# A wider first half of the aggregation matmuls in a graph convolution on one core

**Profile.** The page is one execution under the profiler, slowest core; times in us unless marked ns, Lnnn a source line. Parts: engine busy times, 40 slices in busy tenths (PEclk is TensorE's granted clock), DMA queues, the critical chain, the costliest instruction groups (busy, mean ns, idle before and its releaser), DMA issues.

```text
span 719.1 us, 10843 instructions
## 1 busy us (share of the span) xinstructions
PE 599.2 (83%) x3141; PEld 506.6 (70%) x3141; DVE 368.5 (51%) x1041; ACT 101.9 (14%) x286; POOL 408.6 (57%) x424
## 2 busy tenths in 40 slices
PE   7548979679979797967897786979797978899797
PEld 6537867567868586856786675868585867788686
DVE  6437456455436544545563455455464455445375
ACT  5443111001111011101111010111110111011010
POOL 7364566665556656656555656566666566555600
PEclk8777587685677667968577877587785588556799
DMA  8471111111111111111111111111111111111100
GB/s 226 123 193 31 31 51 40 44 51 36 40 51 38 42 44 44 44 51 40 40 47 40 44 41 43 47 44 39 49 44 40 47 40 44 44 40 40 51 4 15
DMA packets 25005, 37.08 MB, mean 52 GB/s; under 512 B 7213, under 2 KB 17581, under 8 KB 24757
## 3 DMA queue, kind: packets, MB, share of 16 engines
q0 software_dynamic: 13312, 27.30, 14.6%
q1 hardware_dynamic: 11685, 9.69, 5.0%
HBM read 33.49 MB, written 3.47 MB: 51 GB/s over the span
## 4 chain that ended last, share of the span: by engine, by line
PE 58%; another core or an unknown queue 30%; issue 5%; ACT 4%; DVE 1%; ACTq 0%; DVEq 0%
PE w_ps L770 17%; PE fc_ps L765 15%; PE agg_ps L825 11%; PE agg_ps L821 10%; ACT h_sb L414 2%; PE flush_ps L804 1%; PE win_ps L804 1%; ACT xn L374 1%; PE agg_ps L724 1%; ACT idx_now L362 1%; PE w_ps L724 1%; PE flush_ps L799 1%; PE fc_ps L713 0%; DVE agg L262 0%
## 5 line engine op out<-in xcount | busy, mean ns | idle before, releaser
L341 POOL DMA_INDIRECT y_src<-y_table,idx_now x400 | 388.0, 970 | 269.5 <-issue 135.5
L770 PE MATMUL w_ps<-c_sb,h_sb 100*128 100x128 f32 x840 | 160.6, 353 | 70.3 <-ACT h_sb L414 59.7
L821 PEld LDWEIGHTS agg_ps<-sel,prod 128*128 128x128 f32 x832 | 144.1, 242 | 85.7 <-issue 77.5
L770 PEld LDWEIGHTS w_ps<-c_sb,h_sb 100*128 100x128 f32 x840 | 145.7, 261 | 78.2 <-ACT h_sb L414 66.4
L825 PE MATMUL agg_ps<-sel,prod 128*128 128x126 f32 x832 | 162.2, 348 | 14.3 <-issue 14.1
L825 PEld LDWEIGHTS agg_ps<-sel,prod 128*128 128x128 f32 x832 | 139.1, 248 | 17.1 <-issue 17.1
L414 ACT ACTIVATE h_sb<-fc_ps 100x512 f32<-100x512 f32 x105 | 62.8, 598 | 578.4 <-PE fc_ps L765 328.7
L765 PE MATMUL fc_ps<-len_sb,fc_sb 80*100 (+1 forms) x212 | 144.3, 769 | 0.1
L821 PE MATMUL agg_ps<-sel,prod 128*128 128x42 f32 x832 | 135.3, 318 | 9.1 <-issue 9.0
L559 DVE SCALAR_TENSOR_TENSOR sel<-c_sb,dst_rel,ea_sb 128x168 f32<-128x168 f32 x420 | 137.3, 389 | 2.6 <-issue 0.2
L601 DVE TENSOR_TENSOR agg<-agg,agg_ps 128x168 f32 x105 | 34.2, 326 | 171.4 <-PE agg_ps L825 79.4
(11 more groups left out here) (90 smaller groups left out, 196.5 us busy)
## 6 DMA issues: line engine op xcount, KB each, us to landing
y_src<-y_table,idx_now POOLq DMA_INDIRECT x400
len_sb<-lengths_dram SPq DMA_DIRECT2D x3, 640.0 KB
out_dram<-out_sb SPq DMA_DIRECT2D x14, 128.0 KB
y_table<-xn SPq DMA_DIRECT2D x6, 256.0 KB
ea_sb<-edge_at_dram SPq DMA_DIRECT2D x1, 840.0 KB
out_sb<-x_dram SPq DMA_DIRECT2D x1, 832.0 KB
out_sb<-x_dram SPq DMA_DIRECT2D x1, 512.0 KB
c_sb<-consts_dram SPq DMA_DIRECT2D x1, 375.0 KB
```

The lines of the kernel that those rows point to most:

```text
L341: pool.indirect_dma_start(y_src[:, slot, t, 0:FEAT], None, y_table[:, :], bass.IndirectOffsetOnAxis(idx_now[:, slot, t:t + 1], 0),).then_i ...
L770: last = nc.tensor.matmul(w_ps[i][:, t * P:(t + 1) * P], h_sb[:, i, t * P:(t + 1) * P], fc2_sb[:, :], start=True, stop=True)
L821: nc.tensor.matmul(agg_ps[i][:, 0:WIN], prod[:, i, t, 0, :], sel[:, i, t, 0, :], start=(t == 0), stop=(t == TQ - 1))
```

**Old kernel.**

| | before |
|---|---|
| time, median of 3 (lowest to highest) | 552.61 us (551.49 to 560.17) |
| span of the profiled execution | 719.1 us |
| mean granted TensorE clock in it | 0.729 |
| TensorE matmuls, busy | 599.2 us, 83% |
| TensorE weight loads, busy | 506.6 us, 70% |
| VectorE, busy | 368.5 us, 51% |
| GpSimd, busy | 408.6 us, 57% |
| ScalarE, busy | 101.9 us, 14% |
| chain that ended last: TensorE | 58% |
| chain that ended last: another core or an unknown queue | 30% |

**Reference program.**

```python
h = silu(edge_length_embedded @ W_fc1 / sqrt(10))
w1, w2, w3, w4 = split(h @ W_fc2 / sqrt(100), 4)          # 32 columns each
x0s, x1s = y0[edge_src], y1[edge_src]
mid0a = w1 * x0s * ea0
mid0b = w4 * einsum('eum,em->eu', x1s, ea1) / sqrt(3)
mid1a = (w2 * x0s)[:, :, None] * ea1[:, None, :]
mid1b = w3[:, :, None] * x1s * ea0[:, None, :]
agg = segment_sum(concat(mid0a, mid0b, mid1a, mid1b), edge_dst) / sqrt(16)
# then a linear map of agg, plus a linear map of the node itself, plus x
```

**Patch.** The first half of each quad's sums is multiplied by three direction numbers, 126 columns, where it was one. The columns of the edge numbers are rotated by one, so that `ea0` is the last of four: the first half takes numbers 1 to 3, the second half 0 to 2. The sums that are wanted then lie side by side, in columns 84 to 251, and VectorE reads these 168; the first 84 columns are written and never read.

```diff
+DIR = NK - 1
+SUMS = slice((DIR - 1) * WIN, 2 * DIR * WIN)
...
-                    nc.vector.memset(agg_ps[1][:, 0:NK * WIN], 0.0).then_inc(agg_done, 1)
+                    nc.vector.memset(agg_ps[1][:, SUMS], 0.0).then_inc(agg_done, 1)
...
-                    here, here, agg_ps[i][:, 0:NK * WIN].rearrange("p (k n) -> p k n", k=NK),
+                    here, here, agg_ps[i][:, SUMS].rearrange("p (k n) -> p k n", k=NK),
...
                         for t in range(TQ):
-                            nc.tensor.matmul(agg_ps[i][:, 0:WIN], prod[:, i, t, 0, :], sel[:, i, t, 0, :],
+                            nc.tensor.matmul(agg_ps[i][:, 0:DIR * WIN], prod[:, i, t, 0, :],
+                                             sel[:, i, t, 1:NK, :].rearrange("p k n -> p (k n)"),
                                              start=(t == 0), stop=(t == TQ - 1))
                         pe.wait_ge(prod_b_done, step + 1)
                         for t in range(TQ):
-                            last = nc.tensor.matmul(agg_ps[i][:, WIN:NK * WIN], prod[:, i, t, 1, :],
-                                                    sel[:, i, t, 1:NK, :].rearrange("p k n -> p (k n)"),
+                            last = nc.tensor.matmul(agg_ps[i][:, DIR * WIN:2 * DIR * WIN], prod[:, i, t, 1, :],
+                                                    sel[:, i, t, 0:DIR, :].rearrange("p k n -> p (k n)"),
                                                     start=(t == 0), stop=(t == TQ - 1))
...
-        "edge_at": tiles(padded(ea, E), TQ),
+        "edge_at": tiles(padded(np.roll(ea, -1, axis=1), E), TQ),
```

**Effect.** The edit saved 0.52% of the run time.

The changed kernel takes 552.48 us (median of 20 runs, 549.41 to 553.61). The kernel before, run beside it, takes 556.62 us (median of 20, 550.70 to 560.17). The ratio is 0.9948 with a 95% interval of 0.9923 to 0.9974: about half a per cent faster, some 3 to 4 us.

What follows compares the result with a forecast made beforehand. It took TensorE to set the pace: some 85 us of start and end, then 104 quads at 4.5 us each. Of 70 us lost to half clock 42 return, less 17 for columns: 25 won, giving 528 us, range 500 to 565.

Steps and rivals of the forecast that it cites:

- The price of the columns: First half of the aggregation on TensorE: widening costs 0.28 or 0.16 us per quad, 17 us at full clock, 29 at half.
- filling the narrow piece lifts the clock: Narrow first half on TensorE, the one sparse piece: filled with columns, full clock returns sooner; three fifths of 70 us back.
- the sum of the gain: TensorE over 104 quads: 70 us lost at half clock, 42 come back, less 17 for columns, so 25 us won.
- The quarter: TensorE in the timed runs: 4.5 us per quad, as if 26 of 104 quads ran at half clock, 2.7 us lost each.
- The limit that was named: GpSimd: 400 gathers and their issue make 523 us; if they pace the run, it stays near 552; within 2%: chance 0.28.
- The wait of 4.70 us: TensorE in the first profile: a 4.70 us wait for gathered rows, after which it is at half speed.

**Why the prediction was wrong.**

The main cause of the measured outcome: GpSimd's gathers, not TensorE, set the pace of the loop before and after the change. After it their 400 issues run from 26.8 to 535.7 us of a span of 549.6, one every 1.28 us, four to a quad (512 edges), while TensorE needs about 3.7 us of each 5.1 at full clock. Before it, in a second profile that agrees with the timed runs, they run from 28.5 to 538.3 us of 551.6: 509.9 us against 508.9. With two of the four gathers left out, both versions fell to about 448 us. A clock that rises from 0.886 to 0.994 on average thus could give back almost nothing: the ratio is 0.9948.

- **The price of the columns (0.16 us per quad at full clock, 17 us in all) was wrong.** It was taken from the difference of two durations, 1.14 and 0.98 us for eight matmuls. Durations of pipelined pieces overlap with the next one. By starts, with two gathers of four left out so that TensorE sets the pace, a quad takes 3.54 us with the narrow piece and 3.54 with the wide one, and the two kernels take 448.95 and 448.06 us. The price is nil at full clock.
- **That filling the narrow piece lifts the clock was right.** With the direction numbers in the new order and the first half still narrow the clock was 0.897, in the unchanged kernel 0.886, with the change 0.994. Why the narrow pieces get the lower of the two levels so often, these runs do not show; with two gathers left out, and so without waits, the narrow kernel kept 0.985.
- **The step that failed is the sum of the gain**: "104 quads have 4.5 us each, as if a quarter ran at half clock: 26 x 2.7 = 70 us lost", of which 42 were to come back. It spread the timed run over quads as if TensorE filled them, and read half clock as lost time. The quarter itself was close: a mean clock of 0.886 is half clock for 0.23 of the span. What was wrong is that this time is lost to the kernel. The second profile of the unchanged kernel shows stretches of half clock at 228 to 252 us with GpSimd at its full rate, 19 gathers in 24 us. A quad at half clock is 1.7 us over the pace, one at full clock 1.6 under it, so TensorE catches up. The measured gain is 3 to 4 us in place of 25.
- **The limit that was named was the case.** The prediction had it that 400 gathers with their issue make 523 us, and that the time then stays near 552; it got the smaller chance. In the profile it came from GpSimd waited 134 us besides, in an execution of 719.1 us when timed runs took 552, with waits of ScalarE for something that the profile does not name (243.6 us). The wait of 4.70 us that was put down to gathered rows there ended, by its row, with ScalarE's silu. The 523 us of work that it could not shorten beside a timed run of 552.61 left some 30 us for all the rest, and should have been taken as the pace.
- **What little was gained are the longest runs, and these come from the first quads.** There TensorE has rows ready and works without a pause, so time at half clock is not made up before GpSimd runs out of free slots: in one trace of the unchanged kernel TensorE stayed at half clock from 44 to 71 us, and GpSimd waited 4.8 us. With the wide piece in the first eight quads alone, none of 12 runs went over 554.2 us, though the mean clock was 0.894; with it everywhere but there, 5 of 11 runs went over 554.5 us, up to 558.1, at a clock of 0.981. The spread of the runs shows that the first quads matter; that the full slots are the reason is argued from single traces. Nor is the size shown: the median with the first eight quads wide, a ratio of 0.9987 [0.9959, 1.0015], is no gain clear of noise, and in the two comparable profiles the 4.8 us of waiting are nearly balanced by gathers of 971 ns after the change against 961 before.

On the granted clock: time at half of 2.4 GHz in the unchanged kernel is (1 - 0.886) x 2 = 0.23 of the span, some 126 us, if the clock has only its two levels there. The Trainium skill, "TensorE: Matmul & The Clock Gate", section "Terms", puts the penalty of throttled time at that time times one minus the granted share, which here would be some 63 us, an estimate from its rule. No run here bears that out, since the change removed nearly all of the throttled time and 3 to 4 us came back: the rule prices TensorE's work, not a kernel that waits elsewhere.

On the gathers: one of 128 rows of 512 bytes occupies GpSimd for 0.94 us, and the next begins 0.30 us after it. The Trainium skill, "DMA: Bandwidth & Descriptors", section "Anatomy of one DMA — SWDGE (gpsimd) path", calls the making of descriptors a small, variable part of a fixed cost of about 2 us; the landing of 2.5 us after the issue agrees roughly with the latter, and the 1.25 us per gather on the issuing engine, which paces this kernel, is not small. Whether the 0.94 us are GpSimd's own work or contain a wait for the DMA queue, no run here separates.

**What to carry to other kernels.**

Before a faster engine is given a price, find the engine that is never kept waiting: here its work and issue, 400 times 1.25 us, nearly fill the timed run. A profile whose span is far from the timed runs shows the price of single instructions but not the waits; take those from one that agrees with the times. Here a dip of the clock cost next to nothing where TensorE had a wait of 1.3 us in each quad to make it up from; the one loss seen in the unchanged kernel, 4.8 us, lay in the first quads, where work lies ready.

**What the runs showed that was not expected.**

- 84 more columns in each of four fp32 matmuls per quad cost nothing at full clock: 3.54 us per quad with and without, the first half 0.08 us longer from start to start and the second 0.07 shorter. At half clock and behind a wait, the first half took 1.61 us narrow (43.72 to 45.33 us, unchanged kernel) and 1.83 wide (44.69 to 46.52, changed kernel); no kernel here spent long enough at half clock with wide pieces to show whether the second half gives that back.
- The kernel took as long with TensorE at 0.886 of its clock on average as at 0.994, within the half per cent of the ratio 0.9948.
- The narrow kernel has a lower clock when it waits in each quad (0.886) than when it works without a pause (0.985, with two gathers left out), though its pieces are the same. In the profile of the changed kernel 57 waits of about 1.2 us or more left the clock up; in that of the unchanged one 27 such waits came with 11 falls to half, in the same stretch from 45 to 540 us.
